# One stacked tile for the network's tail, and new written orders on all engines

**Trace summary.** One profiled execution on the slowest core, in us unless ns is written; L12 is line 12 of the kernel. 1 busy time (PEld: TensorE's weight loads), 2 busy tenths in 40 slices (PEclk: granted clock), 3 DMA queues, 4 the chain that ended last, 5 costly groups with the idle time before them and its releaser, 6 DMA issues. The chain is left out here.

```text
span 4502.2 us, 90636 instructions
## 1 busy us (share of the span) xinstructions
PE 4329.1 (96%) x31384; PEld 2927.0 (65%) x31384; DVE 3480.2 (77%) x8566; ACT 3273.4 (73%) x7769; POOL 1363.7 (30%) x1829
## 2 busy tenths in 40 slices
PE   8899999999999998799999999999999999999988
PEld 7644444444444443577777777777777777777767
DVE  7699889999988984577777777777777777777745
ACT  2268778777777777587878787776877878787853
POOL 3212222222222222333333333333333333333303
PEclk9889999999999999799999999999999999999989
DMA  8823443333433331100000000010100000000007
GB/s 289 287 42 64 76 97 75 69 55 58 81 71 65 70 62 48 52 25 20 25 20 25 15 20 24 20 52 15 69 25 20 25 20 25 17 27 16 20 18 294
DMA packets 177900, 269.93 MB, mean 60 GB/s; under 512 B 79024, under 2 KB 105264, under 8 KB 176688
## 3 DMA queue, kind: packets, MB, share of 16 engines
q1 hardware_dynamic: 173344, 260.27, 21.3%
q10 hardware_dynamic: 4112, 4.00, 0.4%
HBM read 158.25 MB, written 105.38 MB: 59 GB/s over the span
## 5 line engine op out<-in xcount | busy, mean ns | idle before, releaser
L731 ACT ACTIVATE a_pt<-a_ring 128x512 f32<-128x512 f32 (+3 forms) x2560 | 1168.6, 546 | 335.1 <-PE a_ring L848 325.4
L781 DVE TENSOR_REDUCE a_mx<-a_ring 128x1 f32<-128x512 f32 (+2 forms) x1904 | 1156.8, 667 | 86.5 <-PE a_ring L862 62.7
L1145 POOL TENSOR_TENSOR l_rn<-l_ssm,l_half 128x8 f32<-128x8 f32 x256 | 431.0, 1684 | 1133.7 <-DVE l_ssm L1403 1133.7
L862 PE MATMUL a_ring<-s_ks,s_qs 48*128 48x512 f32 (+3 forms) x2560 | 618.4, 430 | 27.8 <-PEq L136 17.2
L886 PE MATMUL a_ot<-a_pt,a_vt 128*32 128x512 f32 (+3 forms) x5120 | 608.4, 550 | 2.1 <-POOL a_pt L671 1.0
L848 PE MATMUL a_ring<-s_qs,s_ks 49*128 49x512 f32 (+3 forms) x2560 | 605.0, 440 | 1.7 <-DVE a_mx L781 0.2
L1234 ACT ACTIVATE l_pr<-l_pr,l_negm 128x256 f32<-128x256 f32 (+1 forms) x1024 | 505.3, 503 | 2.8 <-DVE l_negm L1455 2.4
L862 PEld LDWEIGHTS a_ring<-s_ks,s_qs 48*128 48x128 f32 x2560 | 299.1, 192 | 308.8 <-DVE a_mx L781 137.0
L848 PEld LDWEIGHTS a_ring<-s_qs,s_ks 49*128 49x128 f32 x2560 | 282.1, 188 | 319.8 <-DVE a_mx L781 111.9
L1250 ACT ACTIVATE l_pr<-l_pr,l_rden 128x256 f32<-128x256 f32 (+1 forms) x1024 | 456.4, 505 | 24.7 <-DVE l_rden L1463 21.8
L1152 POOL TENSOR_TENSOR l_work<-l_work,e_rot 128x512 f32<-128x512 f32 x256 | 345.7, 1350 | 306.5 <-DVE l_work L1411 306.5
(11 more groups left out here) (167 smaller groups left out, 8913.5 us busy)
## 6 DMA issues: line engine op xcount, KB each, us to landing
qk_d<-p_parts SPq DMA_DIRECT2D x16, 2048.0 KB, 10.0
s_qs<-qk_d SPq DMA_DIRECT2D x180, 128.0 KB, 6.8
s_ks<-qk_d SPq DMA_DIRECT2D x180, 128.0 KB, 9.6
e_rot<-rot_s SPq DMA_DIRECT2D x32, 512.0 KB, 3.9
x_d<-l_dx SPq DMA_DIRECT2D x32, 512.0 KB, 2.7
e_xt<-x_d SPq DMA_DIRECT2D x24, 513.0 KB, 4.9
p_x_in<-x SPq DMA_DIRECT2D x16, 512.0 KB, 8.8
x_d<-p_xt SPq DMA_DIRECT2D x16, 512.0 KB, 4.9
```

Source lines behind the costliest of these rows:

```text
L731: act.activation(pt[:, (g * STEPS + s) % NPT, 2 * piece + f, q0:CHUNK], bank("step", g, k, f)[:, q0:CHUNK], ACT.Exp).then_inc(exp_done.sem, 1)
L781: dve.tensor_reduce(mx[:, pr, f:f + 1, t, kc], ring[:, banks[f], 0:w], AX.X, ALU.max)\
L862: mm = pe.matmul(bank("unit", G, n, f)[:, 0:w], qs[rows, v, pr, q0:q0 + P], ks[rows, v, pr, kc * CHUNK:kc * CHUNK + w], start=True, stop=k ...
L1145: pool.tensor_tensor(out=rn[:, a * HEADS:(a + 1) * HEADS], in0=ssm[:, a * HEADS:(a + 1) * HEADS], in1=half[:, 0:HEADS], op=ALU.pow).then_i ...
```

**Starting point.**

- time, median of 3 executions: 4491.24 us (4490.78 to 4496.64)
- profiled execution, its span: 4502.2 us
- PE busy in the span: 4329.1 us (96%)
- PEld busy: 2927.0 us (65%)
- DVE busy: 3480.2 us (77%)
- ACT busy: 3273.4 us (73%)
- POOL busy: 1363.7 us (30%)

**Task.**

```python
# x: 4 x 2048 x 256, float32; per layer:
h = shift_token(x); q, k, v = split(h @ wqkv)          # 8 heads of 64
q, k = l2norm(q) * qs, l2norm(k) * ksc; q, k = rotary_xpos(q, k)
x = x + local_attention(q, k, v) @ wo                  # window 128
h = layernorm(shift_token(x)) * lg + lb
a, g = split(h @ w1 + b1)                              # 682 each
x = x + (a * gelu(g)) @ w2 + b2                        # w2: 682 x 256
```

**Patch.** The tail's high and low parts go into one tile, `u_tail`: rows 0 to 41 are high, rows 64 to 105 low, and the rest is zeroed once. The tail's rows of `w2` are repeated at row 64. The tail's `net_out` is then two products, `w2_lo` and `w2_hi` with the whole tile, where three were made. The orders of PE, ACT, DVE and POOL in `layers` are written anew; the excerpt shows ACT's and PE's around the network, and the rest of them (DVE's and POOL's whole lists too) is changed in the same manner.

```diff
+        u_tail = sb("u_tail", [P, CHUNK], F32R)
...
-            pool.wait_ge(init, 3)
+            pool.memset(u_tail[:, :].bitcast(F32), 0.0).then_inc(init, 1)
+            pool.wait_ge(init, 4)
...
                 rows = gate_rows(k % MT)[1]
-                act.activation(u_hi[rows, k % 2], gl[rows, k % 2], ACT.Copy).then_inc(S["u_hi_ready"].sem, 1)
+                high = u_tail[rows, :] if k % MT == MT - 1 else u_hi[rows, k % 2]
+                act.activation(high, gl[rows, k % 2], ACT.Copy).then_inc(S["u_hi_ready"].sem, 1)
...
                 do("high", 2 * c - 1)
+                do("exps", 16 * c + 7)
                 do("keep_p", 16 * c + 5)
+                do("scale_p", 16 * c + 6)
                 do("square", 8 * c + 8)
-                do("exps", 16 * c + 7)
+                do("scale_p", 16 * c + 7)
                 do("gelu", 6 * c - 6)
-                do("high_o", 4 * c)
+                do("square", 8 * c + 9)
+                do("gelu", 6 * c - 5)
+                do("keep_p", 16 * c + 6)
                 do("high_q", 4 * c + 3)
-                do("gelu", 6 * c - 5)
                 do("high_u", 6 * c - 6)
-                do("scale_p", 16 * c + 7)
-                do("square", 8 * c + 9)
+                do("keep_p", 16 * c + 7)
+                do("high_o", 4 * c + 1)
+                do("high_u", 6 * c - 5)
                 do("gelu", 6 * c - 4)
-                do("keep_p", 16 * c + 6)
-                do("keep_p", 16 * c + 7)
-                do("high_u", 6 * c - 5)
-                do("high_o", 4 * c + 1)
-                do("high_k", 4 * c + 3)
-                do("square", 8 * c + 10)
                 do("gelu", 6 * c - 3)
                 do("high_u", 6 * c - 4)
                 do("high_u", 6 * c - 3)
                 do("gelu", 6 * c - 2)
-                do("square", 8 * c + 11)
                 do("gelu", 6 * c - 1)
+                do("high_k", 4 * c + 3)
+                do("square", 8 * c + 10)
                 do("high_u", 6 * c - 2)
                 do("high_u", 6 * c - 1)
                 do("exps", 16 * c + 8)
+                do("square", 8 * c + 11)
                 do("exps", 16 * c + 9)
...
                 rows = gate_rows(k % MT)[1]
-                dve.tensor_tensor(out=u_lo[rows, k % 2], in0=gl[rows, k % 2], in1=u_hi[rows, k % 2].bitcast(F32),
+                if k % MT == MT - 1:
+                    high, low_ = u_tail[rows, :], u_tail[gate_rows(k % MT)[0], :]
+                else:
+                    high, low_ = u_hi[rows, k % 2], u_lo[rows, k % 2]
+                dve.tensor_tensor(out=low_, in0=gl[rows, k % 2], in1=high.bitcast(F32),
                                   op=ALU.subtract).then_inc(S["u_lo_ready"].sem, 1)
...
-                    steps = three(w2_hi[:, m, cols], w2_lo[:, m, cols], u_hi[:, k % 2], u_lo[:, k % 2])
+                    if m == MT - 1:
+                        steps = [(w2_lo[:, m, cols], u_tail[:, :]), (w2_hi[:, m, cols], u_tail[:, :])]
+                    else:
+                        steps = three(w2_hi[:, m, cols], w2_lo[:, m, cols], u_hi[:, k % 2], u_lo[:, k % 2])
                     for j, (w, x_) in enumerate(steps):
-                        mm = pe.matmul(w2p[:, o], w, x_, start=m == 0 and j == 0, stop=m == MT - 1 and j == 2)
+                        mm = pe.matmul(w2p[:, o], w, x_, start=m == 0 and j == 0,
+                                       stop=m == MT - 1 and j == len(steps) - 1)
                 mm.then_inc(S["w2m_done"].sem, 1)
...
+                do("weigh", 16 * c + 3)
+                do("spread", c - 1)
+                do("turn_p", 16 * c + 5)
+                do("turn_q", 4 * c + 3)
+                do("project", 8 * c + 8)
+                do("project", 8 * c + 9)
                 do("net_g", 6 * c - 6)
                 do("net_g", 6 * c - 5)
                 do("net_a", 5 * c - 5)
+                do("turn_p", 16 * c + 6)
                 do("net_a", 5 * c - 4)
-                do("net_g", 6 * c - 4)
+                do("turn_p", 16 * c + 7)
                 do("net_a", 5 * c - 3)
-                do("net_a", 5 * c - 2)
-                do("turn_p", 16 * c + 7)
                 do("weigh", 16 * c + 4)
                 do("weigh", 16 * c + 5)
                 do("weigh", 16 * c + 6)
                 do("weigh", 16 * c + 7)
-                do("turn_k", 4 * c + 3)
+                do("net_g", 6 * c - 4)
                 do("net_g", 6 * c - 3)
-                do("project", 8 * c + 10)
-                do("project", 8 * c + 11)
+                do("net_a", 5 * c - 2)
+                do("net_a", 5 * c - 1)
                 do("net_out", 6 * c - 6)
                 do("net_out", 6 * c - 5)
-                do("net_a", 5 * c - 1)
                 do("net_g", 6 * c - 2)
                 do("net_g", 6 * c - 1)
+                do("turn_k", 4 * c + 3)
                 do("net_out", 6 * c - 4)
+                do("project", 8 * c + 10)
+                do("scores", 8 * c + 4)
                 do("net_out", 6 * c - 3)
-                do("scores", 8 * c + 4)
+                do("project", 8 * c + 11)
                 do("net_out", 6 * c - 2)
                 do("net_out", 6 * c - 1)
                 do("project_v", 4 * c + 4)
...
     w2[:HID] = a["L0_ffn_w2"].transpose(1, 0, 2)
+    w2[(MT - 1) * P + HALF:(MT - 1) * P + HALF + MTAIL] = w2[(MT - 1) * P:HID]
```

More of the change, by code:

```diff
@@ L1161, in around @@
             def around(do, c):
[L1162 to L1180, removed]
+                do("cosines", 8 * c - 1)
+                do("norms", 8 * c)
+                do("norms", 8 * c + 1)
+                do("cosines", 8 * c)
+                do("cosines", 8 * c + 1)
+                do("norms", 8 * c + 2)
+                do("norms", 8 * c + 3)
+                do("cosines", 8 * c + 2)
+                do("cosines", 8 * c + 3)
+                do("norms", 8 * c + 4)
+                do("norms", 8 * c + 5)
+                do("cosines", 8 * c + 4)
+                do("cosines", 8 * c + 5)
+                do("norms", 8 * c + 6)
+                do("cosines", 8 * c + 6)
+                do("norms", 8 * c + 7)
+                do("load", 2 * c + 2)
+                do("root", c - 1)
+                do("load", 2 * c + 3)
             program(pool, dict(load=load, norms=norms, cosines=cosines, root=root),
@@ L1306, in around @@
                 do("keep_p", 16 * c - 1)
+                do("exps", 16 * c + 1)
                 do("scale_p", 16 * c)
                 do("high_o", 4 * c - 1)
-                do("exps", 16 * c + 1)
+                do("scale_p", 16 * c + 1)
+                do("exps", 16 * c + 2)
+                do("square", 8 * c + 6)
                 do("keep_v", 4 * c + 2)
-                do("square", 8 * c + 6)
-                do("scale_p", 16 * c + 1)
                 do("keep_p", 16 * c)
-                do("exps", 16 * c + 2)
+                do("exps", 16 * c + 3)
                 do("high_q", 4 * c + 2)
+                do("square", 8 * c + 7)
                 do("keep_p", 16 * c + 1)
-                do("square", 8 * c + 7)
-                do("exps", 16 * c + 3)
                 do("scale_p", 16 * c + 2)
@@ L1321, in around @@
                 do("high_k", 4 * c + 2)
+                do("keep_p", 16 * c + 2)
                 do("exps", 16 * c + 4)
-                do("keep_p", 16 * c + 2)
                 do("exps", 16 * c + 5)
-                do("squares", c - 1)
                 do("keep_p", 16 * c + 3)
                 do("scale_p", 16 * c + 4)
+                do("squares", c - 1)
+                do("scale_p", 16 * c + 5)
                 do("load", c + 1)
@@ L1330, in around @@
                 do("keep_p", 16 * c + 4)
-                do("scale_p", 16 * c + 5)
                 do("keep_v", 4 * c + 3)
-                do("scale_p", 16 * c + 6)
+                do("high_o", 4 * c)
                 do("high", 2 * c - 2)
                 do("high", 2 * c - 1)
+                do("exps", 16 * c + 7)
                 do("keep_p", 16 * c + 5)
+                do("scale_p", 16 * c + 6)
                 do("square", 8 * c + 8)
-                do("exps", 16 * c + 7)
+                do("scale_p", 16 * c + 7)
                 do("gelu", 6 * c - 6)
-                do("high_o", 4 * c)
+                do("square", 8 * c + 9)
+                do("gelu", 6 * c - 5)
+                do("keep_p", 16 * c + 6)
                 do("high_q", 4 * c + 3)
-                do("gelu", 6 * c - 5)
                 do("high_u", 6 * c - 6)
-                do("scale_p", 16 * c + 7)
-                do("square", 8 * c + 9)
+                do("keep_p", 16 * c + 7)
+                do("high_o", 4 * c + 1)
+                do("high_u", 6 * c - 5)
                 do("gelu", 6 * c - 4)
-                do("keep_p", 16 * c + 6)
-                do("keep_p", 16 * c + 7)
-                do("high_u", 6 * c - 5)
-                do("high_o", 4 * c + 1)
-                do("high_k", 4 * c + 3)
-                do("square", 8 * c + 10)
```

(174 more changed lines are left out.)

**Effect.** Run time stayed within half a per cent, up by 0.44%.

| | before | after |
|---|---|---|
| median, us | 4493.94 (4490.78 to 4497.53, 4 runs) | 4515.32 (4511.17 to 4519.72, 4 runs) |
| ratio, 95% interval | | 1.0044 [1.0029, 1.006] |
| span of the profiled execution, us | 4502.2 | 4509.4 |
| PE / DVE / ACT / POOL busy, us | 4329.1 / 3480.2 / 3273.4 / 1363.7 | 4297.4 / 3576.4 / 3272.0 / 1374.0 |

The change costs 21 us. The spans differ by 7 us only, since in the profiled execution of before the layers began 12 us later, at 1803.0 us against 1790.9 us, behind code that the change does not touch.

A forecast was written before the change was run, and what follows sets the result against it. The prediction took TensorE's own stream of products in the layers as the limit: 4491 us less 14.7 us for the removed products, with the orders counted as zero, gave 4476.5, forecast as 4477 us, range 4457 to 4497.

The forecast's parts named there:

- TensorE's stream is the limit, so 64 products of 0.23 us come off the end, 14.7 us: In the layers: PE is busy 496 of 500 us, so 64 removed tail products at 0.23 us save 14.7 us.
- The copy and subtraction of the tail keep their sizes: At the network's tail: copy and subtraction stay as large as before; the new tile is zeroed only once.
- The orders are zero within 15 us: Rewritten engine orders in the layers: they can win little or lose, and count as zero within about 15 us.
- The strongest other way: Network's first product, second half: four packed blocks make PE wait 0.8 us a chunk, 25.6 us, ending at 4502 us.

**Why the prediction was wrong.**

The main cause of the loss: the new orders let VectorE's rotations (the products with the rotary table) run beside GpSimd's cosine product, which lengthens them from 418 to 1059 ns on average, and TensorE waits behind them. With that product replaced by an operation of at least the same length that does not disturb VectorE, the changed kernel falls from 4515.3 to 4478.2 us (from 1.0044 to 0.9957 of the kernel before), while the kernel before stays where it was under the same replacement (4498.2 us against 4498.0). That 4478.2 us is near the 4477 us forecast is chance: the computation is not whole there, and its gain is an earlier start of the pipeline, not the products that went.

- **TensorE's stream is the limit, so 64 products of 0.23 us come off the end, 14.7 us.** This step failed. The price was right (with the stacking alone, all orders as before, the last two steps of a chunk take 2.40 us in place of 2.86, 0.46 less), the place was not looked at. Soon behind the tail TensorE waits for a softmax, in 33 waits of 17.9 us in all already before. That chain of VectorE and ScalarE starts ahead of the products that went. With the stacking alone, in the old orders, the wait became 39.3 us and the time rose by 0.16% [0.05, 0.26]; with the tail's subtraction also written back to its own partitions it was 31.1 us and the time that of before. In the new orders the products did not pay either: with the cosine product replaced as above, the median distance from one chunk's second network product to the next one's was 78.5 us, as before the change. An engine that is 99% busy in a stretch can still have its removed work turned into waiting, if what goes stands between the start of another engine's chain and the wait for its end.
- **The copy and subtraction of the tail keep their sizes.** By duration yes, 0.68 and 0.69 us; by what the subtraction takes from VectorE no. It now writes 64 partitions further down, and from the start of the operation ahead of it to the start of the one behind it the timeline counts 0.92 us in place of 0.68. With the stacking alone the kernel took 4504.9 us; with the subtraction written back to its own partitions besides (the tail's low part left out), it took 4497.1 us, the time of before. The Trainium skill, VectorE: DVE Perf Modes, section "Two Vector instructions with no wait between them", says that an instruction whose output starts in another group of 32 partitions than the last output into the same memory starts only when every earlier one has finished. The trace with the stacking alone agrees: the subtraction starts 0.03 us after the end of the operation ahead, and the next one 0.03 us after its end, where they overlapped by 0.08 to 0.09 us before.
- **The orders are zero within 15 us.** This failed in size. In the profiled executions they are two large terms of opposite sign: the first product of `net_out` (the network's second product) comes 24 us sooner after the layers' start, and the 31 distances from one chunk's `net_out` to the next one's cost 45 us more (2480.5 us in all, against 2435.4). The sum with the 2 us won at the end is 19 us, near the 21 us measured. Of the 45 us 40 go with the cosine product replaced (2440.3 us). I compared the orders by which steps stand beside each other on TensorE, and did not put VectorE's list beside GpSimd's.
- **The strongest other way: four blocks of six products of the network's first product, now back to back, make TensorE wait 0.8 us for gelu and the gating in every chunk.** The place and the size were near: the row of blocks takes 6.35 us where 5.72 us is free of waits, 0.63 us. The reason was another. The blocks can run back to back without a wait, and do so once VectorE's rotation and subtraction ahead of those gelus have their own length again, as with the cosine product replaced (5.72 us). The larger wait, 0.8 us a chunk for the key's low part, was not named; it has the same origin.
- What the overlap does: the second half of a rotation that started at 2707.36 us, inside GpSimd's product of 2707.22 to 2708.57 us, ended at 2708.86, 0.29 us after it: 1.50 us where it takes 0.42 us alone. The Trainium skill, SBUF — State Buffer, section "Who interferes with whom", says that a VectorE instruction with two SBUF inputs contends with a GpSimd instruction that reads SBUF. The same page, section "Summary: rules for kernel authors", says that of two such instructions the second to issue is blocked until the first finishes. The trace of the changed kernel agrees for the cosine product: rotations (two SBUF inputs) went from 418 to 1059 ns on average beside it, while the subtraction of `o_lo`, with one input in PSUM, took 680 ns without the product and 681 ns beside it.
- What stays open: no run had both the whole computation and TensorE free of the new waits. Moving one rotation behind the subtraction that makes the key's low part brought the ratio to the kernel before from 1.0044 to 1.0032, with intervals that overlap; moving two rotations removed both waits, but put a third behind a sum that had moved along, and the time was 4518.1 us. And that the pipeline fills 24 us sooner was seen in all traces with the new orders (120 to 127 us from the layers' first product to the first `net_out`, against 148 to 151 us with the old ones) but not traced to single steps. Part of it is likely the clock: TensorE's granted clock in that stretch, an average over its two levels of 1.2 and 2.4 GHz, was 0.85 before and 0.97 after, and TensorE was busy 118.8 us against 107.0 us for nearly as many instructions (736 and 726). By these rows an estimate is 12 of the 24 us; why the clock was higher with the new orders was not tried.

**What to carry to other kernels.**

Price removed work by what waits next on that engine and when the awaited chain started: here work that lay between the start of a chain and the wait for its end did not come off the end. When written orders change, lay the lists of VectorE and GpSimd beside each other and look which two-input SBUF operations now meet; compare the mean duration of the same instruction in both traces first, since a wait that the profile puts down to a third engine (here gelu) can begin there. An order with little slack is hard to mend by moving a line or two: of three attempts here none came back to the time of before (4510.8, 4548.9 and 4518.1 us), as in each TensorE waited in another place instead.

**What the runs showed of the hardware.**

- A GpSimd product over 512 columns can stop a VectorE operation with two SBUF inputs almost for its whole length (0.42 us became up to 1.51 us), and the other way round VectorE's sum ahead stretched GpSimd's product from 1.30 to 1.67 us. But GpSimd's power over 8 columns, which also reads SBUF and lasts 1.64 us or more, left rotations beside it alone (425 ns in the changed kernel, 418 ns where the power took the cosine product's place): how long an instruction shows on GpSimd does not say how long it is in VectorE's way. The Trainium skill, SBUF — State Buffer, section "Summary: rules for kernel authors", says that the second to issue is blocked until the first finishes. For this power the trace does not agree, and the measurement decides.
- The tail's subtraction, which writes 64 partitions further down than its neighbours, cost VectorE about 0.24 us of overlap with them (0.92 us in place of 0.68 from the start of the one ahead to the start of the one behind), invisible in its own duration (0.69 us against 0.68).
